# Message-phase scores from split operands (three passes, 256 columns), the weights moved to the other side, and new orders on VectorE and ScalarE

### What is the reference?

```python
h = hidden_state
for l in range(2):
    m_left = einsum('bsh,oh->bso', h, W_left[l])
    m_right = einsum('bsh,oh->bso', h, W_right[l])
    u_left = einsum('bih,bjh->bij', h, m_left) / temper
    u_right = einsum('bih,bjh->bij', h, m_right) / temper
    u = u_left * adj_tri + u_left * diag_mask + u_right * swapaxes(adj_tri, 1, 2)
    delta_exp_u = exp(u) * adj
    attention = delta_exp_u / (sum(delta_exp_u, axis=2, keepdims=True) + 1e-10)
    h_lin = einsum('bsh,oh->bso', h, W_lin[l]) + b_lin[l]
    h = relu(_layer_norm(matmul(attention, h_lin), ln_a[l], ln_b[l]))
```

### What does the change do?

In the message phase only:

- The scores h W^T h^T are associated the other way. The weights of the two messages are laid out untransposed by the host, so that the product nT = W^T h^T stands on the side of the columns and h on the side that is loaded as weights. One matmul now covers both sides (left and right) of a graph: 256 columns.
- nT is kept as a high and a low part. ScalarE writes the high part (before: the fp32 copy), and VectorE subtracts it from the PSUM ring slot to get the low part (`dve_low_messages`, new, four per stage and pair); only this subtraction frees the slot. The scores are then `product`, three fp32r passes.
- VectorE's order is rewritten around these subtractions: the context work is cut into scale, stats and aggregate, and the other pieces are put between them. ScalarE's copies of h in stage B move ahead of one message copy and its high part behind two, and some message copies of stage B move.
- For room in SBUF, the graph phases (L1 and L2) use 4 of the 8 places of x, and the tiles c and t of the message phase lie in the places left.
- TensorE's order of products is as before.

```diff
     def pe_scores(self, pe, k):
-        self.h_copied(pe, k)
         for n in (4, 5):
             pe.wait_ge(self.free[n % 2].sem, at(self.free[n % 2], k, n // 2 + 1))
         pe.wait_ge(self.shift_ready.sem, at(self.shift_ready, k, 0))
         for g in range(G):
             t = slice(g * P, (g + 1) * P)
-            for side in range(2):
-                out = self.U[:, (2 * g + side) * P:(2 * g + side + 1) * P]
-                for c in range(C):
-                    ins = nc.tensor.matmul(out, self.mT[:, side, c, t], self.hT_f[:, c, t],
-                                           start=c == 0, stop=c == C - 1)
+            ins = product(nc, self.U[:, 2 * g * P:2 * (g + 1) * P],
+                          [(self.hT.hi[:, c, t], self.hT.lo[:, c, t]) for c in range(C)],
+                          [(self.nT.hi[:, :, c, t], self.nT.lo[:, :, c, t]) for c in range(C)])
         ins.then_inc(self.u_full.sem, 1)
...
     def act_messages(self, act, k, side, half):
-        nc.scalar.activation(self.mT[:, side, chunks[0]:chunks[-1] + 1, :],
+        nc.scalar.activation(self.nT.hi[:, side, chunks[0]:chunks[-1] + 1, :],
                              self.ring[n % 2][:, 0:len(chunks) * T].rearrange("p (c t) -> p c t", t=T),
-                             ACT.Copy).then_inc(self.free[n % 2].sem, 1)
+                             ACT.Copy).then_inc(self.n_hi_ready.sem, 1)
...
+    def dve_low_messages(self, dve, k, side, half):
+        nc, n = self.nc, 2 + 2 * side + half
+        chunks = ((0, 1), (2,))[half]
+        cs = slice(chunks[0], chunks[-1] + 1)
+        dve.wait_ge(self.n_hi_ready.sem, at(self.n_hi_ready, k, n - 1))
+        nc.vector.tensor_tensor(self.nT.lo[:, side, cs, :],
+                                self.ring[n % 2][:, 0:len(chunks) * T].rearrange("p (c t) -> p c t", t=T),
+                                self.nT.hi[:, side, cs, :].bitcast(F32), ALU.subtract
+                                ).then_inc(self.free[n % 2].sem, 1)
...
             def body_2(k, more, late):          # ScalarE
+                B.act_h(act, k, hi=False)
                 A.act_messages(act, k + 1, 0, 1)
-                B.act_h(act, k)
                 A.act_messages(act, k + 1, 1, 0)
+                B.act_high_h(act, k)
+                A.act_messages(act, k + 1, 1, 1)
+                B.act_messages(act, k, 0, 0)
                 if late:
                     B.act_rstd(act, k - 1)
-                A.act_messages(act, k + 1, 1, 1)
-                B.act_messages(act, k, 0, 0)
                 B.act_messages(act, k, 0, 1)
                 if more:
                     norm.act_rstd(act, k + 2)
+                B.act_messages(act, k, 1, 0)
                 A.act_exp_u(act, k + 1)
-                B.act_messages(act, k, 1, 0)
                 B.act_messages(act, k, 1, 1)
...
             def body_2(k, parity, more, late):  # VectorE
+                A.dve_low_messages(dve, k + 1, 0, 1)
+                A.dve_low_messages(dve, k + 1, 1, 0)
                 B.dve_low_h(dve, k)
+                A.dve_lin(dve, k + 1, 0)
+                A.dve_low_messages(dve, k + 1, 1, 1)
                 if more:
-                    norm.dve_moments(dve, k + 2, parity)
+                    norm.dve_stats(dve, k + 2, parity)
+                B.dve_low_messages(dve, k, 0, 0)
+                if more:
+                    norm.dve_aggregate(dve, k + 2)
                 if late:
                     B.dve_normalise(dve, k - 1)
-                A.dve_lin(dve, k + 1, 0)
+                B.dve_low_messages(dve, k, 0, 1)
                 A.dve_weighted(dve, k + 1, 1 - parity)
+                B.dve_low_messages(dve, k, 1, 0)
                 A.dve_delta_t(dve, k + 1, 1 - parity)
+                B.dve_low_messages(dve, k, 1, 1)
                 if more:
                     norm.dve_xhat(dve, k + 2)
                 A.dve_lin(dve, k + 1, 1)
-                A.dve_context(dve, k + 1, 0)
-                B.dve_weighted(dve, k, parity)
-                A.dve_context(dve, k + 1, 1)
+                A.dve_scale_context(dve, k + 1, 0)
+                A.dve_stats(dve, k + 1, 0)
+                B.dve_weigh(dve, k, parity)
+                A.dve_scale_context(dve, k + 1, 1)
+                B.dve_add_sides(dve, k)
+                A.dve_aggregate(dve, k + 1, 0)
+                A.dve_stats(dve, k + 1, 1)
                 B.dve_delta_t(dve, k, parity)
                 B.dve_lin(dve, k, 0)
                 if more:
                     A.dve_low_h(dve, k + 2)
                 B.dve_lin(dve, k, 1)
-                B.dve_context(dve, k, 0)
+                A.dve_aggregate(dve, k + 1, 1)
+                B.dve_scale_context(dve, k, 0)
                 A.dve_normalise(dve, k + 1)
-                B.dve_context(dve, k, 1)
+                if more:
+                    A.dve_low_messages(dve, k + 2, 0, 0)
+                B.dve_scale_context(dve, k, 1)
+                B.dve_stats(dve, k, 0)
+                B.dve_stats(dve, k, 1)
+                B.dve_aggregate(dve, k, 0)
+                B.dve_aggregate(dve, k, 1)
...
-        for name, key in (("left", "W_left"), ("right", "W_right"), ("lin", "W_lin")):
-            out[f"l2_{name}{j}"] = chunks(a[f"L2_gnn_{key}"][j].T)
+        for name, key in (("left", "W_left"), ("right", "W_right")):
+            out[f"l2_{name}{j}"] = chunks(a[f"L2_gnn_{key}"][j])
+        out[f"l2_lin{j}"] = chunks(a["L2_gnn_W_lin"][j].T)
```

More of the change, by code:

```diff
@@ L237, with __init__ @@
     SLOTS = 8
-    def __init__(self, nc, core, src, dst):
+    GRAPH_SLOTS = 4
+    def __init__(self, nc, core, src, dst, slots):
         self.nc, self.core, self.src, self.dst, self.buffer = nc, core, src, dst, core.x_places
+        self.slots = slots
         self.loaded = [core.signals(f"x_loaded{j}", 8) for j in range(2)]
@@ L245, in pair @@
     def pair(self, k):
-        return self.buffer[:, bass.ds(G * (k & (self.SLOTS - 1)), G), :]
+        return self.buffer[:, bass.ds(G * (k & (self.slots - 1)), G), :]
     def graph(self, k, g):
-        return self.buffer[:, bass.ds(G * (k & (self.SLOTS - 1)) + g, 1), :][:, 0, :]
+        return self.buffer[:, bass.ds(G * (k & (self.slots - 1)) + g, 1), :][:, 0, :]
     def wait_loaded(self, engine, k, parity):
@@ L254, in load @@
     def load(self, sp, norm, k, parity):
-        sp.wait_ge(self.stored[parity].sem, dma_at(self.stored[parity], k - self.SLOTS, parity))
+        sp.wait_ge(self.stored[parity].sem, dma_at(self.stored[parity], k - self.slots, parity))
         sp.sem_inc(self.core.unwatched.sem, 1)
@@ L318, in dve_moments, with dve_stats @@
     def dve_moments(self, dve, k, parity):
+        self.dve_stats(dve, k, parity)
+        self.dve_aggregate(dve, k)
+    def dve_stats(self, dve, k, parity):
         nc = self.nc
@@ L323, in dve_moments, with dve_aggregate @@
             nc.vector.bn_stats(self.stats[:, g, :], self.x.graph(k, g)).then_inc(self.stats_done.sem, 1)
+    def dve_aggregate(self, dve, k):
+        nc = self.nc
         for g in range(G):
@@ L405, in attention_phase @@
         wq, wv, wk = weights[:3]
-        x = Residual(nc, core, core.dram["x" if is_first else "x_mid"], core.dram["x_mid" if is_first else "out"])
+        x = Residual(nc, core, core.dram["x" if is_first else "x_mid"], core.dram["x_mid" if is_first else "out"],
+                     Residual.SLOTS)
         norm = InputNorm(nc, core, ctx, tag, x)
@@ L1184, in __init__ @@
         self.adj = sb("adj", [P, 2, G, P])
-        self.c = sb("c", [P, G, D])
-        self.t = sb("t", [P, G, D])
+        if kind == 1:
+            self.c = sb("c", [P, G, D])
+            self.t = sb("t", [P, G, D])
+        else:
+            spare = G * (Residual.GRAPH_SLOTS + 2 * index)
+            self.c = core.x_places[:, spare:spare + G, :]
+            self.t = core.x_places[:, spare + G:spare + 2 * G, :]
         self.stats = sb("stats", [P, G, 6])
@@ L1209, in __init__ @@
             self.adjT = sb("adjT", [P, 2, G, P])
-            self.mT = sb("mT", [P, 2, C, T])
+            self.nT = Split(sb("nT_hi", [P, 2, C, T], F32R), sb("nT_lo", [P, 2, C, T], F32R))
             self.lin = sb("lin", [P, G, D + 1])
@@ L1239, in __init__ @@
             self.w_ready = sig("w_ready", 2)
+            self.n_hi_ready = sig("n_hi_ready", 4)
         self.ctx_full = sig("ctx_full", G)
@@ L1401, in pe_gather, with act_h @@
                          ).then_inc(self.ctx_full.sem, 1)
-    def act_h(self, act, k):
+    def act_h(self, act, k, hi=True):
         nc = self.nc
@@ L1417, in act_h, with act_high_h @@
             ins.then_inc(self.free[n].sem, 1)
+        if hi:
+            self.act_high_h(act, k)
+    def act_high_h(self, act, k):
+        nc = self.nc
         self.h_copied(act, k)
@@ L1477, in dve_shift, with dve_row_max @@
     def dve_shift(self, dve, k):
+        self.dve_row_max(dve, k)
+        self.dve_negate(dve, k)
+    def dve_row_max(self, dve, k):
         nc = self.nc
@@ L1482, in dve_shift, with dve_negate @@
```

(46 more changed lines are left out.)

### What does the profiler show before the change?

The page is one execution under the profiler, slowest core; times in us unless marked ns, Lnnn a source line. Parts: engine busy times, 40 slices in busy tenths (PEclk is TensorE's granted clock), DMA queues, the critical chain, the costliest instruction groups (busy, mean ns, idle before and its releaser), DMA issues. The chain is left out here.

```text
span 3297.7 us, 77984 instructions
## 1 busy us (share of the span) xinstructions
PE 3110.7 (94%) x25664; PEld 2872.3 (87%) x25664; DVE 2463.0 (75%) x5042; ACT 1646.1 (50%) x5686; POOL 1059.4 (32%) x1103
## 2 busy tenths in 40 slices
PE   7999999978999999999997999999999969999998
PEld 6999999967888888888886999999999968999997
DVE  6888888866778778778874666666766747878886
ACT  5777877762322323322323333333333327888887
POOL 3333333322333334334331222221122223444442
PEclk9999999988999999999998999999999989999999
DMA  3111111111110111011002111111111111111110
GB/s 119 43 42 45 45 38 45 40 47 68 37 38 27 37 38 35 29 38 38 27 30 69 39 48 48 48 48 48 48 48 48 40 41 41 56 51 49 51 56 31
DMA packets 145229, 149.19 MB, mean 45 GB/s; under 512 B 9744, under 2 KB 142736, under 8 KB 145168
## 3 DMA queue, kind: packets, MB, share of 16 engines
q1 hardware_dynamic: 145168, 148.42, 14.5%
HBM read 98.05 MB, written 50.33 MB: 45 GB/s over the span
## 5 line engine op out<-in xcount | busy, mean ns | idle before, releaser
L766 ACT ACTIVATE l_probs<-l_s,l_s_shift 128x128 f32<-128x128 f32 x1536 | 593.9, 397 | 7.3 <-DVE l_s_shift L915 7.1
L773 ACT ACTIVATE l_probsT<-l_back 128x512 f32<-128x512 f32 x384 | 217.0, 599 | 174.3 <-PE l_back L610 174.3
L766 ACT ACTIVATION_READ_ACCUMULATOR l_probs<-l_s,l_s_shift 128x1 f32 x1536 | 301.6, 196 | 0.0
L906 DVE TENSOR_TENSOR l_s<-l_SO,l_bias 128x1536 f32<-128x1536 f32 x128 | 224.8, 1756 | 51.7 <-PE l_SO L601 39.4
L1636 POOL TENSOR_SCALAR l_second_t<-l_second_t 128x768 f32<-128x768 f32 x62 | 173.4, 2798 | 221.4 <-DVE l_second_t L1596 221.4
L911 DVE TENSOR_REDUCE l_s_max<-l_s 128x12 f32<-128x1536 f32 x128 | 223.1, 1743 | 2.3
L1438 ACT ACTIVATE l_second_hs<-l_second_ring,l_second_diag_r 128x384 f32<-128x384 f32 x64 | 37.2, 581 | 369.3 <-PE l_second_ring L113 369.3
L610 PE MATMUL l_back<-ident,l_probs 128*128 128x128 f32 x1536 | 214.7, 277 | 6.5 <-ACT l_probsT L773 4.1
L610 PEld LDWEIGHTS l_back<-ident,l_probs 128*128 128x128 f32 x1536 | 181.2, 142 | 15.5 <-issue 6.6
L111 PE MATMUL l_front<-l_hT_hi,l_wq_hi 128*128 128x256 f32 x576 | 176.5, 306 | 3.6 <-DVE l_hT_lo L885 3.6
L1625 POOL TENSOR_SCALAR_AFFINE_SELECT l_first_w<-l_first_adjT 128x256 f32<-128x256 f32 x32 | 13.6, 425 | 494.6 <-DMA l_first_adjT<-in_adjT 494.6
(11 more groups left out here) (280 smaller groups left out, 10984.2 us busy)
## 6 DMA issues: line engine op xcount, KB each, us to landing
x_mid<-x SPq DMA_DIRECT2D x96, 384.0 KB, 2.5
x<-x_mid SPq DMA_DIRECT2D x96, 384.0 KB, 3.3
x<-in_x SPq DMA_DIRECT2D x32, 384.0 KB, 3.3
out<-x SPq DMA_DIRECT2D x32, 384.0 KB, 2.5
l_adj<-in_adj SPq DMA_DIRECT2D x64, 128.0 KB, 2.9
l_first_adj<-in_adj SPq DMA_DIRECT2D x64, 128.0 KB, 2.4
l_second_adj<-in_adj SPq DMA_DIRECT2D x64, 128.0 KB, 2.1
l_first_adjT<-in_adjT SPq DMA_DIRECT2D x32, 128.0 KB, 2.5
```

The lines of the kernel that those rows point to most:

```text
L766: ins = nc.scalar.activation(probs[:, g, r, c, :], s[:, g, r, c, :], ACT.Exp, bias=s_shift[:, g, r, c:c + 1], accum_out=s_sum[:, g, c, r:r ...
L773: nc.scalar.activation(probsT[:, g, c].rearrange("p r k -> p (r k)"), back[slot][:, :], ACT.Copy).then_inc(back_free[slot].sem, 1)
L906: nc.vector.tensor_tensor(s[:, g], S, b[:, None, None, :].to_broadcast([P, R, C, P]), ALU.add).then_inc(s_taken.sem, 1)
```

### How long did it take before?

| | value |
|---|---|
| time, median of 3 | 3297.96 us (3296.66 to 3299.84) |
| profiled execution, its own time | 3299.45 us |
| profiled execution, span | 3297.7 us |
| mean granted TensorE clock | 0.983 |
| TensorE matmul busy | 3110.7 us (94%) |
| TensorE weight load busy | 2872.3 us (87%) |
| VectorE busy | 2463.0 us (75%) |
| ScalarE busy | 1646.1 us (50%) |
| GpSimd busy | 1059.4 us (32%) |
| first and last matmul of the scores (L1388, stage A) | 1767.3 and 2648.3 us |

### What happened to the run time?

Change in run time: +0.39%.

The kernel became slower: 3311.05 us (3309.55 to 3312.66) against 3298.76 us (3296.48 to 3299.85) for the kernel before, ratio 1.0039, 95% interval 1.0026 to 1.0052. TensorE has less to do (3092.0 us busy, before 3110.7) and VectorE more (2588.2 us, before 2463.0).

The account below looks back on a forecast made before the run. TensorE was taken to bound the message phase: 35 us freed over 31 rounds, 19 left after waits, less some 3 for the first and last pairs, gives 16 us saved: 3282 us, between 3262 and 3306.

Parts of the forecast that it names:

- TensorE bounds the message phase, and the new products free 0.57 us a stage, 1.1 us a round: Scores on TensorE: 2.68 us of fp32 instructions become 2.11 us a stage, saving 35 us over 31 rounds.
- VectorE gets 4.4 us of subtractions a round and still fits: VectorE in the message phase: from 19.5 to 24 us in a round of about 27.3, leaving 12% slack.
- TensorE gives back half a microsecond a round in waits: TensorE waits in each round take back 0.5 of the 1.1 us freed, leaving 19 us saved over 31 rounds.
- about half a microsecond at one of them: TensorE waits about half a microsecond for A's low part of h, made later by the new VectorE order.
- shorter waits: At A's message fills, TensorE waits that take another part of the 0.5 us a round given back; no separate size.
- The first and last pairs lose 3 us: The first and last pairs, without overlap, lose some 3 us to the longer copy chain.
- The way to the other side: VectorE's fixed order is late for several ring slots, TensorE waits 1.5 us a round, about 3313 us; slower given 0.17.

### Why was the prediction wrong?

It was said that the change makes the kernel faster, 3282 us (3262 to 3306). It measured 3311.05 us, slower than the 3298.76 us before. A round, here, is one turn of the message phase's loop (stage B of one pair of graphs and stage A of the next): 28.29 us before, 28.76 after. Distances on TensorE are medians of the rounds between 1900 and 2200 us.

- **TensorE bounds the message phase, and the new products free 0.57 us a stage, 1.1 us a round.** Right, and slightly low. From the start of A's scores to A's second linear product TensorE took 5.86 us before and 5.20 after (0.66 less); for B, from A's first context to A's transposes, 3.97 before and 3.42 once nothing waits there (0.55 less): 1.21 us a round.
- **VectorE gets 4.4 us of subtractions a round and still fits.** Right as a load: they measured 0.69 and 0.42 us each, and VectorE went from 206.33 to 243.23 us in 300. With two of its pieces moved it does the same work (244.24 us) and the kernel takes 3273.93 us.
- **TensorE gives back half a microsecond a round in waits.** This is the step that failed. The waits are 1.9 us a round, 1.8 more than before, at three places. The prediction put about half a microsecond at one of them, which was near the truth, but set the whole give-back at that half, which left almost nothing for the second and did not see the third. I had checked VectorE's sum of work and not when each piece of its order starts and what it then meets.
  - *0.64 us before A's second context, which I did not foresee at all.* B's normalising now ends later, and GpSimd's two instructions, which start from it, begin 3.5 us behind A's scores in place of 0.4 us ahead. So the second of them, the add of the residual, lies on VectorE's two xhat instructions; the one that meets it took 1.99 us in place of 0.47, and all that stands behind it in VectorE's order came 1.5 us late. With only xhat moved ahead of the add the kernel went from 3311.05 to 3289.42 us, a round from 28.76 to 28.12. The lateness of the normalising is one of place and not of load: it stands behind B's first message fill, on ScalarE by the new order and on VectorE by the subtraction of that fill. With all subtractions cut to one column (low parts left out) GpSimd began just as late, 3.5 us, and with the new orders and no subtractions at all 3.0 us. Putting the normalising back ahead of that fill was not tried.
  - *About 0.6 us before A's first fill.* I had named this one, and where it comes from (A's second context is scaled ahead of B's sum of sides), and sized it about right; 0.13 us of it had been there before. With the sum back ahead of the scaling, on top of xhat moved, the wait went, the kernel took 3273.93 us and the round 27.59. The new orders alone, with the old products, show the same wait: 3311.15 us.
  - *0.64 us at the third and fourth fill of A's ring.* I had spoken of shorter waits here and left next to nothing for them. A slot is free only after ScalarE's copy (0.60 us) and VectorE's subtraction (0.69 us), and TensorE has only the fourth fill, 1.05 us, to do meanwhile. The fills and the linear product took 4.84 us before and 5.48 after. With the subtractions on one column they took 4.94; with ScalarE's copy of A's second fill moved ahead of its copies of B's h nothing changed, 27.58 us a round.
- **The first and last pairs lose 3 us.** Wrong in sign: the rounds begin 4.3 us earlier than before, and behind the last weighing of B both kernels need the same time (613.6 us before, 613.3 after). Of the 4.3 us, 2.0 lie ahead of the phase's first transposes (1750.70 us before, 1748.67 after). The other 2.3 us lie within the first pair, where the granted clock from 1780 to 1790 us was 0.72 before and 1.00 after and the six transposes of B there took 1.54 us before and 0.87 after. Which edit brings this about was not tried.

The main cause, then: the products saved 1.21 us of TensorE a round, and waits of 1.9 us, of which only 0.13 us had been there before, took back more than that. 1.9 - 0.13 - 1.21 is 0.56 us a round; the rounds between 1900 and 2200 us took 28.32 us before and 28.86 after, 0.54 more, and all of them together 0.47 more on average. Two of the three waits, 1.17 us a round, hang on where two pieces of VectorE's work stand, not on how much there is: with both moved the full computation ran 0.70% faster than before (ratio 0.9930), against 0.39% slower. That they are the new orders' fault alone would be wrong too: the old orders with the subtractions put in took 3309.12 us, with xhat behind GpSimd's add there as well.

The way to the other side that I had named, 1.5 us of waits a round and 3313 us, came within 2 us of the measured time, and a chance of 0.17 was too low for it. That it came so near is partly luck: both what was saved and what was waited for were larger than it had them, the loss it added for the first and last pairs was a gain, and of the waits only 0.64 us stood at ring slots, where it had put them.

### What carries over to other kernels?

When an engine with a fixed order gets 18% more work (206.33 to 243.23 us in 300), its share of the time says little; lay out one round on every engine, and ask of each wait on the bounding engine which piece now stands ahead of its releaser, and which pieces now overlap another engine that they did not overlap before. A saving on the bounding engine shows in full only when the chain copy, subtraction, slot free is no longer than the work between two uses of the slot; here 0.60 + 0.69 us against 1.05 us was already too long. Moving two pieces of VectorE's order was worth more (37 us) than the change itself cost (12 us), so look at the timeline before giving up such a change.

### What did the runs show of the hardware?

- VectorE's tensor_scalar from SBUF to SBUF (384 fp32 columns, 0.47 us) took 1.99 us when it began during GpSimd's tensor_tensor of 1.85 us, and ended 0.2 us after it (2060.70 against 2060.47). In the kernel before, VectorE's sum of two SBUF tiles (0.42 us) took 1.15 to 1.32 us in the same way, ending behind GpSimd's add. The Trainium skill, "SBUF — State Buffer", section "Who interferes with whom", says that VectorE and GpSimd share one pair of SBUF ports, that a VectorE instruction with two SBUF inputs meets a GpSimd instruction that reads SBUF there, that tensor_scalar can take a mode that uses both pairs, and that the one that comes second is then fully blocked. For the add the traces agree.
- During GpSimd's tensor_scalar of 2.77 us they do not slow each other: the trace after the change has VectorE's sum of two SBUF tiles inside it at 0.43 us, and with xhat moved both xhat instructions (0.87 us together) ran inside it. By the words of the same section of the Trainium skill this GpSimd instruction, which reads SBUF, would have held up the sum of the two tiles; here the measurement decides, and it did not.
